# Attention steps: one fp32 exponential on ScalarE, every high part cast on VectorE, a quarter of the subtractions on GpSimd

## The chip, the cores and the metric

The program runs on the 8 cores of one Trainium2 chip, each with TensorE (PE), VectorE (DVE), ScalarE (ACT), GpSimd (POOL) and SyncE (SP, which only issues DMAs here). The time is that of the slowest core in microseconds of the device, the median of the runs. The cores do the same amount of work and don't exchange data.

## What is computed

A transformer block on `x` of 4 x 4096 x 1024 in fp32, cut to what matters here:

```python
xn = layernorm(x)
qkv = einsum('bnc,dc->bnd', xn, qkv_w) + qkv_b          # 16 heads of 64
attn = softmax(einsum('bhqd,bhkd->bhqk', q, k) * scale)
out = einsum('bhqk,bhkd->bhqd', attn, v)
x = x + (out @ proj_w.T + proj_b) + ffn(xn)             # 2 experts of 8, picked by token 0
```

Each core has one batch element's 4096 keys and half of its queries, 2048.

## The kernel before, in words

Matmuls run in bf16 with operands split in two: a high part (the fp32 value rounded to bf16) and a low part (what is left). The program has three stages: projection of K, Q and V with the layer norm (to some 990 us), attention (to some 3130 us), and the two expert layers with the output projection.

Attention goes through `NS` = 1024 steps `i`: 16 heads, 4 blocks of 512 queries in a head, and 16 steps a block, each of 256 keys (`NKP` = 16, `NBLK` = 64 blocks). A step makes the scores of 256 keys by 512 queries, transposed, so keys lie on the partitions, in two halves side by side: a tile of 128x1024.

- TensorE, `scores(i)`: four matmuls (lines 391 and 392) into score bank `ps_s[i % 2]`, once `p32` of step i-2 has been made (`s_p32`). In the loop behind `scores(i)` come `pv_hi(i-2)`, two matmuls of the values with `phi`, the high part of the exponentials (line 410), and after every fourth step `pv_lo`, which does four steps at once: eight half-wide matmuls with `plo`, the low part (line 425), and sixteen quarter-wide ones that sum the columns of `phi` and `plo` into `ps_c` (line 433). It ends with `s_BC`, which gives `phi` and `plo` buffers free (rings of 8).
- ScalarE, `exps(i)`: in an even step it reads the bank twice, for `phi` in bf16 (line 592) and for `p32`, the same in fp32 (line 596); in an odd step only for `p32`. There are 3 `p32` buffers (`p` in the trace), so step i waits for the subtraction of step i-3.
- VectorE: for each odd i, `cast_hi(i)` (line 852, `phi` from `p32`), then `split_lo(i-1)` and `split_lo(i)` (line 845, `plo = p32 - phi`).
- At the end of a block, behind `exps` of the next block's step 4, ScalarE's `evac` copies `ps_c` to `csb` (line 606) and half of `ps_a` to `ysb` (line 607); VectorE's `join` (line 862) adds the halves. Once in two heads (128 steps) come `z_inv`, `a_norm`, `a_hi` and `a_lo`, which normalise.
- GpSimd only issues DMAs in this stage: per block the store of the column sums `csb` (line 969), and per two heads a round through HBM that spreads and inverts them (lines 977 to 986). In the projection stage it squares 128x512 tiles (line 937).
- SyncE loads the next heads (`ld_qk`, `ld_v`) and stores results (`st_a`).

Each engine runs its instructions in the order in which they are written; semaphores tie them. This is the order in ScalarE's steps:

```python
scalar.wait_ge(s_S, i + 1)
if i % 2 == 0:
    ...
    scalar.activation(out=phi[i % PRING][:], in_=ps_s[i % 2][:], func=AF.Exp, ...)
if i >= 3:
    scalar.wait_ge(s_plo, i - 2)
scalar.activation(out=p32[i % 3][:], in_=ps_s[i % 2][:], func=AF.Exp, ...)
```

Of the kernel before, what the change touches and what calls it, by code (L numbers as in the profile page):

```python
# [22 lines left out]
NQB = NQ // 512  # L23
# [35 lines left out]
def build_nc():  # L59
# [42 lines left out]
    with g:  # L102
# [159 lines left out]
        s_p32 = sem("s_p32")  # L262
        s_plo = sem("s_plo")
        s_BC = sem("s_BC")
# [68 lines left out]
        def _(tensor):  # L333
# [62 lines left out]
            def pv_hi(i):  # L396
                h, kp, n = head_of(i), kp_of(i), i // NKP
                if i % 2 == 0:
                    tensor.wait_ge(s_phE, i // 2 + 1)
                else:  # L400
                    tensor.wait_ge(s_phC, i // 2 + 1)
# [107 lines left out]
        def _(scalar):  # L509
# [73 lines left out]
            def exps(i):  # L583
# [4 lines left out]
                scalar.wait_ge(s_S, i + 1)  # L588
                if i % 2 == 0:
# [27 lines left out]
            for i in range(NS):  # L617
                exps(i)
                if i % NKP == 4 and i >= NKP:
                    evac(i // NKP - 1)  # L620
                if i % (2 * SPH) == 22 and i >= 2 * SPH:
                    a_hi(i // (2 * SPH) - 1)
            evac(NBLK - 1)

# [19 lines left out]
        def _(vector):  # L644
# [192 lines left out]
            def split_lo(i):  # L837
                vector.wait_ge(s_p32, i + 1)
                if i % 2 == 0:
                    vector.wait_ge(s_phE, i // 2 + 1)  # L840
                    if i >= PRING:
                        vector.wait_ge(s_BC, (i - PRING) // G + 1)
                else:
                    vector.wait_ge(s_phC, i // 2 + 1)
                vector.tensor_tensor(out=plo[i % PRING][:], in0=p32[i % 3][:], in1=phi[i % PRING][:],  # L845
                                     op=ALU.subtract).then_inc(s_plo, 1)

            def cast_hi(i):
                vector.wait_ge(s_p32, i + 1)
                if i >= PRING:  # L850
                    vector.wait_ge(s_BC, (i - PRING) // G + 1)
                vector.tensor_copy(phi[i % PRING][:], p32[i % 3][:]).then_inc(s_phC, 1)  # L852

# [31 lines left out]

            for i in range(1, NS, 2):
                cast_hi(i)
                split_lo(i - 1)
                split_lo(i)
                if i % NKP == 5 and i >= NKP:  # L890
                    join(i // NKP - 1)
                if i >= 2 * SPH:
                    if i % (2 * SPH) == 13:
                        z_inv(i // (2 * SPH) - 1)
                    if i % (2 * SPH) == 19:
                        a_norm(i // (2 * SPH) - 1)
                    if i % (2 * SPH) == 25:
                        a_lo(i // (2 * SPH) - 1)
# [28 lines left out]
        def _(gpsimd):  # L927
# [31 lines left out]
            for n in range(NT):  # L959
# [4 lines left out]
                if 24 <= n + 6 < 56:  # L964
                    gather(n + 6)
            for n in range(NBLK):
                h, qb = divmod(n, NQB)
                gpsimd.wait_ge(s_cs, n + 1)
                gpsimd.dma_start(out=ZP_s[h, :, qb * 512:(qb + 1) * 512],  # L969
                                 in_=csb[n % 2][0:128:32, :]).then_inc(s_zp[n % 2], 16)  # L970
                if n % 8 == 7:
                    p = n // 8
                    for j in range(2):
                        gpsimd.wait_ge(s_zp[j], 64 * (p + 1))
                    if p >= 1:
                        gpsimd.wait_ge(s_zs, p)
                    gpsimd.dma_start(out=zt[:], in_=ZP_s[2 * p:2 * p + 2].rearrange(
                        "h a (p j) -> p h a j", j=16)).then_inc(s_zt, 16)
                    gpsimd.wait_ge(s_rz, p + 1)
                    gpsimd.dma_start(out=RZ_s[2 * p:2 * p + 2].rearrange("h (p j) -> p h j", j=16),  # L980
                                     in_=rz[:]).then_inc(s_rzs, 16)
                    gpsimd.wait_ge(s_rzs, 16 * (p + 1))
                    if p >= 1:
                        gpsimd.wait_ge(s_on, p)
                    for j in range(2):
                        gpsimd.dma_start(out=rzb[64 * j:64 * j + 64, :],
                                         in_=RZ_s[2 * p + j:2 * p + j + 1, :].broadcast_to([64, NQ])
                                         ).then_inc(s_rzb, 16)


        @blk.sync
        def _(sync):
# [147 lines left out]
            for h in range(1, H):  # L1140
                if h + 1 < H:
                    ld_qk(h + 1)
                    ld_v(h + 1)
                else:
                    sync.wait_ge(s_BC, (h * SPH) // G)
                    ld_xc(0)
                if h % 2 == 0:
                    st_a(h // 2 - 1)

            sync.wait_ge(s_BC, NS // G)  # L1150
            ld_xc(1)
# [120 lines left out]
```

## Time and profile before

| | |
|---|---|
| median of 3 runs | 3978.9 us (3978.48 to 3982.87) |
| the profiled execution | 4016.19 us, span of its slowest core 4014.6 us |
| spans of the cores | 3948.9 to 4014.6 us |
| granted TensorE clock, mean of a core | 0.971 to 0.991 |
| TensorE matmuls busy | 3677.9 us (92%) |
| VectorE busy | 2034.8 us (51%) |
| ScalarE busy | 1973.0 us (49%) |
| GpSimd busy | 214.9 us (5%) |

A core's span runs from its first to its last instruction; the profiled execution's own time is that of the whole program. Matmuls overlap in a pipeline, so a busy share of TensorE is not its rate. Rows of the timeline merge neighbours of one kind (x2), and their duration is then that of both.

### The profile page before, as it was taken

The page shows a single profiled execution, that of the slowest core. Times are in us where ns is not written, and L with a number is a line of the kernel's source. Part 1 is how long each engine was busy: PE and PEld are TensorE (multiplying, and loading weights), DVE is VectorE, ACT ScalarE, POOL GpSimd, SP SyncE. Part 2 cuts the span into 40 slices and gives each one's busy share as a digit, 9 for nine tenths or more (in the row PEclk, how much of TensorE's full clock was granted, in tenths as well). Part 3 has the DMA queues.
Part 4 walks back from the last instruction along what each step waited for, and adds up shares of the span by engine and source line. Part 5 has one row for each costly group of instructions (what it writes and reads, how often), then busy time and mean ns, then how long its engine had stood idle before and what let it go on. Part 6 is the DMA issues. An engine that isn't in the chain of part 4 may idle for free.

```text
span 4014.6 us, 56488 instructions; the slowest of 8 cores (3948.9 to 4014.6 us)
## 1 busy us (share of the span) xinstructions
PE 3677.9 (92%) x20068; PEld 1504.2 (37%) x20068; DVE 2034.8 (51%) x2168; ACT 1973.0 (49%) x2053; POOL 214.9 (5%) x236
## 2 busy tenths in 40 slices
PE   5899899999988888888888888888888989999999
PEld 2344344444333333333333333333333434444444
DVE  4443332332777777777777777777777311100000
ACT  2222211112777878777778787787787312200000
POOL 0232110000000000000000000000000000000000
PEclk9888899999999999999999999999999989999999
DMA  6488543334111012101110121011100343432201
GB/s 192 130 251 264 140 121 90 100 90 134 66 33 44 15 30 55 33 6 50 33 44 17 27 54 33 7 49 33 44 22 12 100 153 126 142 105 95 100 32 32
DMA packets 125154, 311.17 MB, mean 78 GB/s; under 512 B 16056, under 2 KB 65336, under 8 KB 109776
## 3 DMA queue, kind: packets, MB, share of 16 engines
q1 hardware_dynamic: 116304, 281.18, 23.5%
q0 software_dynamic: 8576, 26.37, 2.5%
q8 instruction: 168, 2.75, 0.3%
q14 instruction: 106, 0.87, 0.1%
HBM read 201.95 MB, written 105.55 MB: 77 GB/s over the span
## 4 chain that ended last, share of the span: by engine, by line
PE 72%; ACT 10%; issue 10%; DMA 4%; DVE 2%; SPq 1%; ACTq 0%; DVEq 0%; POOL 0%; POOLq 0%
PE ps_s L391 9%; ACT p L596 8%; PE ps_s L392 7%; PE ps_a L425 6%; PE ps_c L433 6%; PE ps_a L410 5%; PE ps_s L364 2%; PE ps_s L365 2%; PE ps_s L366 2%; PE ps_s L360 2%; PE ps_s L361 2%; PE ps_s L362 2%; PE ps_s L480 1%; PE ps_s L481 1%; PE ps_s L479 1%
## 5 line engine op out<-in xcount | busy, mean ns | idle before, releaser
L845 DVE TENSOR_TENSOR plo<-p,phi 128x1024 bf16<-128x1024 f32 x1024 | 1204.9, 1218 | 0.0
L596 ACT ACTIVATE p<-ps_s,nsh 128x1024 f32<-128x1024 f32 x1024 | 1097.9, 1111 | 11.2 <-DVE plo L845 3.2
L391 PE MATMUL ps_s<-qab,kst 128*128 128x512 bf16 x2048 | 779.0, 380 | 228.0 <-ACT p L596 227.4
L592 ACT ACTIVATE phi<-ps_s,nsh 128x1024 bf16<-128x1024 f32 x512 | 569.5, 1112 | 438.3 <-PE ps_s L392 437.4
L392 PE MATMUL ps_s<-qcd,kst 128*128 128x512 bf16 x2048 | 776.8, 379 | 0.0
L852 DVE CAST phi<-p 128x1024 bf16<-128x1024 f32 x512 | 355.2, 694 | 549.8 <-ACT p L596 544.8
L410 PE MATMUL ps_a<-phi,vh 128*128 128x512 bf16 x2048 | 610.1, 379 | 2.0 <-DVE phi L852 2.0
L391 PEld LDWEIGHTS ps_s<-qab,kst 128*128 128x128 bf16 x2048 | 198.6, 97 | 665.5 <-issue 494.6
L410 PEld LDWEIGHTS ps_a<-phi,vh 128*128 128x128 bf16 x2048 | 194.4, 98 | 252.9 <-issue 34.9
L425 PE MATMUL ps_a<-plo,vh 128*64 128x512 bf16 x2048 | 270.0, 385 | 0.0
L433 PE MATMUL ps_c<-phi,ones 128*32 128x512 bf16 x2048 | 267.5, 382 | 0.0
L433 PE MATMUL ps_c<-plo,ones 128*32 128x512 bf16 x2048 | 267.5, 382 | 0.0
L392 PEld LDWEIGHTS ps_s<-qcd,kst 128*128 128x128 bf16 x2048 | 199.3, 97 | 173.1 <-issue 2.2
L904 DVE TENSOR_TENSOR hbl<-g,hbh 128x512 bf16<-128x512 f32 x64 | 44.3, 693 | 308.8 <-ACT g L634 308.8
L364 PE MATMUL ps_s<-xh,wkh 128*128 128x512 bf16 x296 | 119.3, 403 | 46.6 <-DVE xl L690 46.6
L425 PEld LDWEIGHTS ps_a<-plo,vh 128*64 128x64 bf16 x2048 | 94.0, 109 | 161.1 <-issue 108.5
L937 POOL TENSOR_TENSOR sq<-ehi 128x512 bf16<-128x512 bf16 x96 | 114.4, 1200 | 642.0 <-ACT ehi L549 471.0
L433 PEld LDWEIGHTS ps_c<-phi,ones 128*32 128x32 bf16 x2048 | 83.1, 95 | 161.4 <-issue 105.5
L969 POOL DMA_DIRECT2D ZP_s<-csb x64 | 36.6, 572 | 1983.2 <-ACT csb L606 1983.2
L921 DVE SCALAR_TENSOR_TENSOR outb<-ps_s,bias_all,xr 128x512 f32<-128x512 f32 x16 | 12.0, 751 | 228.5 <-PE ps_s L489 228.5
L518 ACT ACTIVATE eoh<-wst 128x1024 bf16<-128x1024 f32 x40 | 42.2, 1056 | 166.6 <-DMA wst<-W,idxw 65.4
L549 ACT ACTIVATE ehi<-ps_s,bqk_sb 128x512 bf16<-128x512 f32 x56 | 38.1, 681 | 171.6 <-PE ps_s L366 171.6
(227 smaller groups left out, 4630.7 us busy)
## 6 DMA issues: line engine op xcount, KB each, us to landing
xn<-xN SPq DMA_DIRECT2D x32, 512.0 KB, 6.6
xt<-xT SPq DMA_DIRECT2D x16, 1024.0 KB, 14.7
V_s<-vt SPq DMA_DIRECT2D x16, 1024.0 KB, 5.7
vh<-V_s SPq DMA_DIRECT2D x16, 1024.0 KB, 12.2
wst<-wblk SPq DMA_DIRECT2D x24, 512.0 KB, 4.9
WH_s<-eoh SPq DMA_DIRECT2D x40, 256.0 KB, 4.3
WL_s<-eol SPq DMA_DIRECT2D x40, 256.0 KB, 5.1
KH_s<-ehi SPq DMA_DIRECT2D x64, 128.0 KB, 3.9
```

Source lines behind the costliest of these rows:

```text
L360: tensor.matmul(dst, a[:, ci, ts], hi[:, ci], start=(ci == 0), stop=False)
L364: tensor.matmul(dst, hi[:, ci], a[:, ci], start=(ci == 0), stop=False)
L391: tensor.matmul(dst, kk, qab[h % 2][:, qb * 512:(qb + 1) * 512], start=True, stop=False)
L392: op = tensor.matmul(dst, kk, qcd[h % 2][:, qb * 512:(qb + 1) * 512], start=False, stop=True)
L410: tensor.matmul(ps_a[n % 2][:], vh[h % 2][:, 2 * kp + j], phi[i % PRING][:, j * 512:(j + 1) * 512], start=(kp == 0 and j == 0), stop=(kp = ...
L425: tensor.matmul(ps_a[n % 2][64 * j:64 * j + 64, :], vh[h % 2][:, 2 * kp + j, 0:64], plo[i % PRING][:, j * 512:(j + 1) * 512], start=False, ...
L433: op = tensor.matmul(ps_c[q:q + 32, :], ones32[:], src[i % PRING][:, j * 512:(j + 1) * 512], start=(kp == 0), stop=(kp == NKP - 1), tile_p ...
L592: scalar.activation(out=phi[i % PRING][:], in_=ps_s[i % 2][:], func=AF.Exp, scale=0.125, bias=shift).then_inc(s_phE, 1)
L596: scalar.activation(out=p32[i % 3][:], in_=ps_s[i % 2][:], func=AF.Exp, scale=0.125, bias=shift).then_inc(s_p32, 1)
L845: vector.tensor_tensor(out=plo[i % PRING][:], in0=p32[i % 3][:], in1=phi[i % PRING][:], op=ALU.subtract).then_inc(s_plo, 1)
L852: vector.tensor_copy(phi[i % PRING][:], p32[i % 3][:]).then_inc(s_phC, 1)
L937: gpsimd.tensor_tensor(out=sq[m % 4][:], in0=ehi[m % 4][:], in1=ehi[m % 4][:], op=ALU.mult).then_inc(s_sq, 1)
```

## The change

ScalarE makes one exponential a step, `p32` in fp32. VectorE casts `phi` from it in every step. The subtraction of every step whose number divides by four moves from VectorE to GpSimd, with a semaphore of its own; VectorE does the other three. `p32` has four buffers instead of three. ScalarE's two copies at a block's end are apart, behind steps 4 and 7, with `join` behind step 8 instead of 5; `a_hi`, `a_norm` and `a_lo` come 6 steps later. The DMAs of the column sums go from GpSimd's queue to SyncE's.

```diff
+XRING = 4
+def phi_by_act(i):
+    return False
+def sub_by_pool(i):
+    return i % 4 == 0
+def count(pick, i):
+    full, rest = divmod(i + 1, 4)
+    return full * sum(pick(j) for j in range(4)) + sum(pick(j) for j in range(rest))
...
-        p32 = [sb(f"p32{i}", o, [128, 1024], F32) for i, o in enumerate((24, 28, 56))]
+        p32 = [sb(f"p32{i}", o, [128, 1024], F32) for i, o in enumerate((24, 28, 56, 196))]
...
             def pv_lo(gr):
-                tensor.wait_ge(s_plo, i0 + G)
+                tensor.wait_ge(s_ploD, count(sub_by_dve, i0 + G - 1))
+                tensor.wait_ge(s_ploP, count(sub_by_pool, i0 + G - 1))
...
             def exps(i):
-                if i % 2 == 0:
+                if phi_by_act(i):
...
-                if i >= 3:
-                    scalar.wait_ge(s_plo, i - 2)
-                scalar.activation(out=p32[i % 3][:], in_=ps_s[i % 2][:], func=AF.Exp,
+                if i >= XRING:
+                    if sub_by_pool(i - XRING):
+                        scalar.wait_ge(s_ploP, count(sub_by_pool, i - XRING))
+                    else:
+                        scalar.wait_ge(s_ploD, count(sub_by_dve, i - XRING))
+                scalar.activation(out=p32[i % XRING][:], in_=ps_s[i % 2][:], func=AF.Exp,
...
                 if i % NKP == 4 and i >= NKP:
-                    evac(i // NKP - 1)
+                    evac_sums(i // NKP - 1)
+                if i % NKP == 7 and i >= NKP:
+                    evac_half(i // NKP - 1)
...
-            for i in range(1, NS, 2):
-                cast_hi(i)
-                split_lo(i - 1)
-                split_lo(i)
-                if i % NKP == 5 and i >= NKP:
+            for i in range(NS):
+                if cast_by_dve(i):
+                    cast_hi(i)
+                if sub_by_dve(i):
+                    split_lo(i)
+                if i % NKP == 8 and i >= NKP:
                     join(i // NKP - 1)
...
-            for n in range(NBLK):
-                h, qb = divmod(n, NQB)
-                gpsimd.wait_ge(s_cs, n + 1)
-                gpsimd.dma_start(out=ZP_s[h, :, qb * 512:(qb + 1) * 512],
...
+            for i in range(0, NS, 4):
+                gpsimd.wait_ge(s_phC, count(cast_by_dve, i))
+                if i >= PRING:
+                    gpsimd.wait_ge(s_BC, (i - PRING) // G + 1)
+                gpsimd.tensor_tensor(out=plo[i % PRING][:], in0=p32[i % XRING][:], in1=phi[i % PRING][:],
+                                     op=ALU.subtract).then_inc(s_ploP, 1)
...
+            def st_zp(n):
+                h, qb = divmod(n, NQB)
+                sync.wait_ge(s_cs, n + 1)
+                sync.dma_start(out=ZP_s[h, :, qb * 512:(qb + 1) * 512],
+                               in_=csb[n % 2][0:128:32, :]).then_inc(s_zp[n % 2], 16)
...
+            for n in range(NBLK):
+                h, qb = divmod(n, NQB)
+                if qb == 0 and 1 <= h < H - 1:
                     ld_qk(h + 1)
                     ld_v(h + 1)
...
+                if n >= 8 and n % 8 == 3:
+                    st_a(n // 8 - 1)
+                st_zp(n)
...
+                if n % 8 == 7:
+                    z_round(n // 8)
```

How the order moves, first on VectorE, steps 50 to 53 before (`p_132` to `p_134` are the `p32` buffers, `phi_137` and up the ring of high parts, `plo_145` and up that of low parts):

```order
L852 CAST phi_140<-p_132 128x1024
L845 TENSOR_TENSOR plo_147<-p_134,phi_139 128x1024
L845 TENSOR_TENSOR plo_148<-p_132,phi_140 128x1024
L852 CAST phi_142<-p_134 128x1024
L845 TENSOR_TENSOR plo_149<-p_133,phi_141 128x1024
L845 TENSOR_TENSOR plo_150<-p_134,phi_142 128x1024
```

and steps 52 to 55 of the changed kernel (`p_132` to `p_135`, `phi_138` and up, `plo_146` and up):

```order
L888 CAST phi_142<-p_132 128x1024
L888 CAST phi_143<-p_133 128x1024
L881 TENSOR_TENSOR plo_151<-p_133,phi_143 128x1024
L888 CAST phi_144<-p_134 128x1024
L881 TENSOR_TENSOR plo_152<-p_134,phi_144 128x1024
L888 CAST phi_145<-p_135 128x1024
L881 TENSOR_TENSOR plo_153<-p_135,phi_145 128x1024
```

A subtraction now reads the `phi` that the instruction just ahead of it writes; before, only every second one read VectorE's own cast, and another subtraction stood between. The missing `plo_150` is GpSimd's.

On ScalarE, around the copies at a block's end, steps 51 to 53 before:

```order
L596 ACTIVATE p_132<-ps_s,nsh 128x1024
L592 ACTIVATE phi_141<-ps_s,nsh 128x1024
L596 ACTIVATE p_133<-ps_s,nsh 128x1024
L606 ACTIVATE csb_153<-ps_c 128x512
L607 ACTIVATE ysb_135<-ps_a 64x512
L596 ACTIVATE p_134<-ps_s,nsh 128x1024
```

and steps 51 to 56 of the changed kernel:

```order
L626 ACTIVATE p_135<-ps_s,nsh 128x1024
L626 ACTIVATE p_132<-ps_s,nsh 128x1024
L633 ACTIVATE csb_154<-ps_c 128x512
L626 ACTIVATE p_133<-ps_s,nsh 128x1024
L626 ACTIVATE p_134<-ps_s,nsh 128x1024
L626 ACTIVATE p_135<-ps_s,nsh 128x1024
L640 ACTIVATE ysb_136<-ps_a 64x512
L626 ACTIVATE p_132<-ps_s,nsh 128x1024
```

Three exponentials stand between the two copies, and no exponential into `phi` is left.

## Rows read from the trace of the kernel before

**Rows 1.** One line's instructions: ScalarE's exponentials into `p`, with first and last start.
```profile
L596 ACT ACTIVATE p<-ps_s,nsh x1024: 1105/1113/1138, 993.8 to 3129.8; 128x1024 f32<-128x1024 f32 x171
```

**Rows 2.** Stretches: us; busy PE, PEld, DVE, ACT, POOL; clock, DMA share, GB/s.
```profile
2012.60:2020.70 8.10, 7.41 (x50) 2.90 (x48) 6.47 (x7) 6.25 (x6) 0.00 (x0) 1.00 0.00 1
```

**Rows 3.** Timeline, TensorE, the same group: start us, us, engine, line, idle before.
```profile
2012.89 0.38 PE L392 MATMUL ps_s<-qcd,kst 128*128 128x512 bf16 x1
2013.11 0.59 PE L410 MATMUL ps_a<-phi,vh 128*128 128x512 bf16 x2
...
2014.40 0.59 PE L410 MATMUL ps_a<-phi,vh 128*128 128x512 bf16 x2
...
2015.69 0.38 PE L391 MATMUL ps_s<-qab,kst 128*128 128x512 bf16 x1 [0.69 <-ACT p L596]
```

**Rows 4.** Timeline, ScalarE, the same group.
```profile
2013.42 1.11 ACT L592 ACTIVATE phi<-ps_s,nsh 128x1024 bf16<-128x1024 f32 x1 [1.48 <-PE ps_s L392]
2014.44 2.11 ACT L596 ACTIVATE p<-ps_s,nsh 128x1024 f32<-128x1024 f32 x2
...
2021.52 1.11 ACT L592 ACTIVATE phi<-ps_s,nsh 128x1024 bf16<-128x1024 f32 x1 [1.53 <-PE ps_s L392]
```

**Rows 5.** Waits, 1000 to 3000 us: total us, times, longest.
```profile
ACT phi L592 <- PE ps_s L392: 409.4, 399, 2.4
...
PE ps_s L391 <- ACT p L596: 209.2, 298, 1.0
...
POOL RZ_s L980 <- DVE rz L873: 72.7, 6, 12.3
```

**Rows 6.** Timeline, VectorE, the same group.
```profile
2012.63 0.69 DVE L852 CAST phi<-p 128x1024 bf16<-128x1024 f32 x1
2013.24 2.35 DVE L845 TENSOR_TENSOR plo<-p,phi 128x1024 bf16<-128x1024 f32 x2
2016.72 0.69 DVE L852 CAST phi<-p 128x1024 bf16<-128x1024 f32 x1 [1.13 <-ACT p L596]
```

**Rows 7.** Groups of instructions, VectorE, 1000 to 3000 us: busy us, mean ns.
```profile
L845 DVE TENSOR_TENSOR plo<-p,phi 128x1024 bf16<-128x1024 f32 x958 | 1127.2, 1218 | 0.0
L852 DVE CAST phi<-p 128x1024 bf16<-128x1024 f32 x479 | 332.3, 694 | 508.7 <-ACT p L596 503.8 <-PE ps_c L433 4.0
...
L878 DVE TENSOR_TENSOR ob<-ob,rzb 128x2048 f32<-128x2048 f32 x7 | 16.0, 2285 | 0.4 <-DMA rzb<-RZ_s 0.4
```

**Rows 8.** Timeline, VectorE, a reduce and the reciprocal that waits for it.
```profile
1292.44 0.36 DVE L870 TENSOR_REDUCE zs<-zt 128x32 f32<-128x128 f32 x1
1292.91 0.35 DVE L873 RECIPROCAL rz<-zs 128x32 f32<-128x32 f32 x1
```

**Rows 9.** One line's instructions: GpSimd's squares, ns min/median/max.
```profile
L937 POOL TENSOR_TENSOR sq<-ehi x96: 1037/1040/3084, 55.4 to 946.9; 128x512 bf16<-128x512 bf16 x96
```

**Rows 10.** Timeline, GpSimd, squares in the projection stage.
```profile
252.98 1.06 POOL L937 TENSOR_TENSOR sq<-ehi 128x512 bf16<-128x512 bf16 x1
...
441.34 3.03 POOL L937 TENSOR_TENSOR sq<-ehi 128x512 bf16<-128x512 bf16 x1 [2.22 <-ACT ehi L549]
455.07 1.04 POOL L937 TENSOR_TENSOR sq<-ehi 128x512 bf16<-128x512 bf16 x1 [10.70 <-ACT ehi L549]
```

**Rows 11.** Timeline, VectorE, at the same places.
```profile
253.09 2.04 DVE L648 SCALAR_TENSOR_TENSOR eol<-wst,eoh 128x1024 bf16<-128x1024 f32 x1 [0.91 <-ACT eoh L518]
...
438.14 5.33 DVE L675 TENSOR_TENSOR xt<-xt,bc 128x2048 f32<-128x2048 f32 x2
...
450.80 1.23 DVE L648 SCALAR_TENSOR_TENSOR eol<-wst,eoh 128x1024 bf16<-128x1024 f32 x1 [0.28 <-ACT eoh L518]
...
454.98 0.75 DVE L703 SCALAR_TENSOR_TENSOR elo<-ps_s,bqk_sb,ehi 128x512 bf16<-128x512 f32 x1 [2.35 <-ACT ehi L549]
```

**Rows 12.** Timeline of all engines, a cast beside GpSimd's DMA instruction.
```profile
1281.01 0.95 POOL L977 DMA_DIRECT2D zt<-ZP_s  x1 [8.20 <-DMA ZP_s<-csb]
...
1281.45 1.00 DVE L852 CAST phi<-p 128x1024 bf16<-128x1024 f32 x1 [1.13 <-ACT p L596]
```

More of the change, by code:

```diff
@@ L31, with cast_by_dve, sub_by_dve @@
 PRING = 8
+XRING = 4
 NPC = 64
+def phi_by_act(i):
[5 more added lines that the diff above has]
+    return full * sum(pick(j) for j in range(4)) + sum(pick(j) for j in range(rest))
+def cast_by_dve(i):
+    return not phi_by_act(i)
+def sub_by_dve(i):
+    return not sub_by_pool(i)
 def chunk_tiles(c):
@@ L262, in build_nc @@
         s_p32 = sem("s_p32")
-        s_plo = sem("s_plo")
+        s_ploD = sem("s_ploD")
+        s_ploP = sem("s_ploP")
         s_BC = sem("s_BC")
@@ L397, in pv_hi @@
                 h, kp, n = head_of(i), kp_of(i), i // NKP
-                if i % 2 == 0:
-                    tensor.wait_ge(s_phE, i // 2 + 1)
+                if phi_by_act(i):
+                    tensor.wait_ge(s_phE, count(phi_by_act, i))
                 else:
-                    tensor.wait_ge(s_phC, i // 2 + 1)
+                    tensor.wait_ge(s_phC, count(cast_by_dve, i))
                 if i % SPH == 0:
@@ L588, in exps @@
                 scalar.wait_ge(s_S, i + 1)
-                if i % 2 == 0:
+                if phi_by_act(i):
                     if i >= PRING:
@@ L619, in _ @@
                 if i % NKP == 4 and i >= NKP:
-                    evac(i // NKP - 1)
-                if i % (2 * SPH) == 22 and i >= 2 * SPH:
+                    evac_sums(i // NKP - 1)
+                if i % NKP == 7 and i >= NKP:
+                    evac_half(i // NKP - 1)
+                if i % (2 * SPH) == 28 and i >= 2 * SPH:
                     a_hi(i // (2 * SPH) - 1)
-            evac(NBLK - 1)
+            evac_sums(NBLK - 1)
+            evac_half(NBLK - 1)
             def gelu(m):
@@ L837, in split_lo @@
             def split_lo(i):
-                vector.wait_ge(s_p32, i + 1)
-                if i % 2 == 0:
-                    vector.wait_ge(s_phE, i // 2 + 1)
+                if phi_by_act(i):
+                    vector.wait_ge(s_p32, i + 1)
+                    vector.wait_ge(s_phE, count(phi_by_act, i))
                     if i >= PRING:
@@ L843, in split_lo @@
                 else:
-                    vector.wait_ge(s_phC, i // 2 + 1)
-                vector.tensor_tensor(out=plo[i % PRING][:], in0=p32[i % 3][:], in1=phi[i % PRING][:],
-                                     op=ALU.subtract).then_inc(s_plo, 1)
+                    vector.wait_ge(s_phC, count(cast_by_dve, i))
+                vector.tensor_tensor(out=plo[i % PRING][:], in0=p32[i % XRING][:], in1=phi[i % PRING][:],
+                                     op=ALU.subtract).then_inc(s_ploD, 1)
             def cast_hi(i):
@@ L851, in cast_hi @@
                     vector.wait_ge(s_BC, (i - PRING) // G + 1)
-                vector.tensor_copy(phi[i % PRING][:], p32[i % 3][:]).then_inc(s_phC, 1)
+                vector.tensor_copy(phi[i % PRING][:], p32[i % XRING][:]).then_inc(s_phC, 1)
             def join(n):
@@ L894, in _ @@
                         z_inv(i // (2 * SPH) - 1)
-                    if i % (2 * SPH) == 19:
+                    if i % (2 * SPH) == 25:
                         a_norm(i // (2 * SPH) - 1)
-                    if i % (2 * SPH) == 25:
+                    if i % (2 * SPH) == 31:
                         a_lo(i // (2 * SPH) - 1)
@@ L965, in _ @@
                     gather(n + 6)
-            for n in range(NBLK):
-                h, qb = divmod(n, NQB)
-                gpsimd.wait_ge(s_cs, n + 1)
-                gpsimd.dma_start(out=ZP_s[h, :, qb * 512:(qb + 1) * 512],
[L970 to L988, printed above, removed]
+            for i in range(0, NS, 4):
[4 more added lines that the diff above has]
+                                     op=ALU.subtract).then_inc(s_ploP, 1)
         @blk.sync
@@ L1139, in _, with z_round @@
                 sync.dma_start(out=w1l[k][:], in_=WL_s[k]).then_inc(s_w1, 16)
-            for h in range(1, H):
-                if h + 1 < H:
+            def st_zp(n):
[3 more added lines that the diff above has]
+                               in_=csb[n % 2][0:128:32, :]).then_inc(s_zp[n % 2], 16)
+            def z_round(p):
+                for j in range(2):
+                    sync.wait_ge(s_zp[j], 64 * (p + 1))
+                if p >= 1:
+                    sync.wait_ge(s_zs, p)
+                sync.dma_start(out=zt[:], in_=ZP_s[2 * p:2 * p + 2].rearrange(
+                    "h a (p j) -> p h a j", j=16)).then_inc(s_zt, 16)
+                sync.wait_ge(s_rz, p + 1)
+                sync.dma_start(out=RZ_s[2 * p:2 * p + 2].rearrange("h (p j) -> p h j", j=16),
+                               in_=rz[:]).then_inc(s_rzs, 16)
+                sync.wait_ge(s_rzs, 16 * (p + 1))
+                if p >= 1:
+                    sync.wait_ge(s_on, p)
+                for j in range(2):
+                    sync.dma_start(out=rzb[64 * j:64 * j + 64, :],
+                                   in_=RZ_s[2 * p + j:2 * p + j + 1, :].broadcast_to([64, NQ])
+                                   ).then_inc(s_rzb, 16)
+            for n in range(NBLK):
+                h, qb = divmod(n, NQB)
+                if qb == 0 and 1 <= h < H - 1:
                     ld_qk(h + 1)
                     ld_v(h + 1)
-                else:
+                if qb == 0 and h == H - 1:
                     sync.wait_ge(s_BC, (h * SPH) // G)
                     ld_xc(0)
[L1147 to L1151, printed above, removed]
+                if n >= 8 and n % 8 == 3:
+                    st_a(n // 8 - 1)
+                st_zp(n)
+                if n == NBLK - 1:
+                    sync.wait_ge(s_BC, NS // G)
+                    ld_xc(1)
+                if n % 8 == 7:
+                    z_round(n // 8)
             st_a(DC - 1)
             sync.wait_ge(s_ast, 32 * DC)
-            sync.wait_ge(s_plo, NS)
+            sync.wait_ge(s_ploD, count(sub_by_dve, NS - 1))
+            sync.wait_ge(s_ploP, count(sub_by_pool, NS - 1))
             for k in range(2):
```

10 lines of the change are left out of this document (6 added, 4 removed).

## The prediction

> **What bounds the kernel now.** I read the steps' pace first, then one group of four steps on each engine, then who waits for whom. The exponentials into `p` start at 993.8 us and the last at 3129.8 us, 1024 of them [rows 1]: 2136.0/1023 = 2.088 us a step, 8.35 us for four steps. Everything outside this stage (some 1,880 us) is touched only by who issues a few DMAs.
>
> A group without evictions lasts 8.10 us; in it VectorE is busy 6.47 us, ScalarE 6.25 us, and the granted clock is 1.00 [rows 2]. TensorE: the last score matmul of a step starts at 2012.89 and what follows at 2013.11, 0.215 us for a matmul (the two decimals give 0.22), so 0.86 us for a step's four score matmuls and 0.43 for its two high-part value matmuls. The pair that starts at 2014.40 has streamed at 2014.83, and the next scores start only at 2015.69, released by ScalarE's `p` [rows 3]. So TensorE stands 0.86 us in the group, and its own work is 8.10 - 0.86 = 7.24 us, of which four times 1.29 us is scores and high part and 7.24 - 5.16 = 2.08 us the `pv_lo` block. ScalarE in the same group: a `phi` exponential at 2013.42, two `p` exponentials from 2014.44 for 2.11 us, and its next cycle of this kind starts 8.10 us later; before the `phi` one it stood 1.48 us, waiting for scores [rows 4]. Over 2,000 us ScalarE waited 409.4 us for scores and TensorE 209.2 us for `p` [rows 5]. **The bound is this exchange:** two score banks, and every second step a bank is read twice, over 2.1 us, before it is free. No engine is full. VectorE shows no wait on the path: three operations, 3.0 us, every two steps [rows 6].
>
> **The change, part by part.**
>
> *ScalarE.* 512 `phi` exponentials go. Each holds it 2014.44 - 2013.42 = 1.02 us [rows 4], 522 us in all, and a bank is then read once a step, 1.11 us. The exchange stops binding: from the last score matmul's start to the exponential's start are 2013.42 - 2012.89 = 0.53 us, then 1.11 us, then 2015.69 - 2015.55 = 0.14 us (2015.55 is 2014.44 + 1.11) [rows 3, 4]: 1.78 us. TensorE meanwhile has 0.22 + 0.43 + 0.86 + 0.43 = 1.94 us of other work. If nothing else bound, a group would take 7.24 us.
>
> *VectorE.* It casts every step (512 more at 0.694 us) and subtracts in three of four (256 fewer at 1.218 us) [rows 7]. By busy time this is 4 x 0.694 + 3 x 1.218 = 6.43 us a group, as before. But order matters: now each subtraction reads the cast just ahead of it and waits for VectorE's own semaphore. The one such pair in the trace is the reduce at 1292.44 for 0.36 and the reciprocal at 1292.91: 0.11 us between [rows 8]. Two subtractions back to back take 2.35 us, so the next one starts 1.13 us behind the first. A cast with its subtraction therefore takes 0.69 + 0.11 + 1.13 = 1.94 us (unrounded), and three of them 5.81 us. Bounds of the 0.11: zero, and 0.20.
>
> *GpSimd.* 256 subtractions of 128x1024 arrive. The trace has GpSimd's two-input operation on 128x512 alone, median 1.040 us, minimum 1.037 [rows 9]; twice as many columns give 2.08 us. Bounds: 1.9 us, if a part of 1.04 is paid once an instruction, and 4.16 us, if bytes count, for `p` is fp32 and `sq` reads bf16. I take 2.08, since that row is the nearest kind and VectorE's two-input forms cost the same per column there at fp32. The Trainium skill, "GPSIMD Engine Reference", section "Elementwise — side-by-side cycle accounting", gives 4497 ns for 2048 columns of fp32; half of that is an estimate of 2.25 us, and the total would be 4158 us instead of 4114. No row here has such an operation at fp32.
>
> *The two engines exclude each other.* This decides the case. GpSimd at 252.98 takes 1.06 us, and VectorE's `eol` operation that starts 0.11 us behind takes 2.04 us [rows 10, 11] where its fellows alone take 1.23: it ended at 255.13, so ran from 253.90, when GpSimd was 0.14 us from its end. The other way: GpSimd at 441.34 took 3.03 instead of 1.04 us; it ended at 444.37, 0.90 us after a VectorE pair on two SBUF operands that ended at 443.47 [rows 10, 11], so it ran 1.04 us from just before that end. But where VectorE reads PSUM and one SBUF tile (`elo`, 454.98), GpSimd beside it takes 1.04 [rows 10, 11]. So a lock: both tiles in SBUF on both sides, and they run one after the other, with some 0.13 us overlap of the tails. The subtractions are such. The cast is one too by another row: beside GpSimd's DMA instruction at 1281.01, the cast begun at 1281.45 took 1.00 us, not 0.69 [rows 12]. That partner is no elementwise operation, so this step is weaker. The Trainium skill, "SBUF — State Buffer", section "Who interferes with whom", lists cast among the operations that can hold the pair shared with GpSimd; by it the cast waits, as I take it, and by a reading of [rows 12] as a matter of DMA instructions alone it would not (a rival below).
>
> *A group, then.* GpSimd starts after cast(4k): 0.26 us behind its end (VectorE's cast starts 2016.72 - 2016.55 = 0.17 us after `p` ends [rows 4, 6]; GpSimd's 455.07 is 0.09 behind VectorE's 454.98 on the same ScalarE result [rows 10, 11]). VectorE's next operation, cast(4k+1), could be ready first, 0.61 us after the start of cast(4k) (2012.63 to 2013.24 [rows 6]). It needs `p`(4k+1). From the end of cast(4k-3): 0.15 to TensorE, 0.43 value matmuls, 2.08 `pv_lo`, 0.86 scores, 0.43, then scores to exponential 0.65 + 0.53, 1.11 exponential, 0.17: 6.41 us. VectorE in that time: 0.11 + 1.13, two steps of 1.94, then cast(4k) 0.69 and GpSimd's 0.26: 6.07 us. GpSimd gets there 0.34 us ahead, and cast(4k+1) is locked out. Length: 0.69 + 0.26 + (2.08 - 0.13) + 5.81 = 8.71 us. Per 128 steps `a_norm` and `a_lo` (2.29 us [rows 7], and as wide a form again) and the reciprocal pair add 5.3 us, 0.17 a group; the join reads PSUM and lies beside GpSimd. **8.88 us**, against 8.35: 0.53 x 256 = +135 us.
>
> *Evictions apart.* Two of 0.6 us on ScalarE, no longer one block of 1.2: the group with them cost 16 x 2.088 - 3 x 8.10 = 9.1 us [rows 1, 2], up to 1.0 us in 16 steps, some 60 us in all. That gain is not added: each eviction holds `p` back 0.6 us, and ScalarE now has 4 x 1.02 = 4.1 us of work in 8.88. If VectorE were free the gain would show in TensorE's 7.24.
>
> *Fourth buffer.* An exponential may run four ahead of its subtraction. `p`(4k+4) waits for GpSimd's one, which ends 0.69 + 0.26 + 2.08 = 3 us after cast(4k) begins: hidden by three further steps, unless GpSimd takes over some 7 us.
>
> *Column-sum DMAs to SP.* 64 stores and 8 rounds leave GpSimd. SP then stands in each round for `rz`, 12 us [rows 5], with the next head's loads behind it; these are needed 64 steps, 130 us, later. Price zero; uncovered it would be that 12 us, eight times.
>
> The sum: the profiled execution took 4016.2 us, 37.3 above the median of 3978.9, so by it 4151; against the median **4114 us**.
>
> **Rivals.**
> 1. *No exclusion for these forms.* VectorE would need 0.61 + 5.81 + 0.15 + 0.17 = 6.74 us a group, TensorE 7.24, with 0.1 for evictions 7.34: 3979 - 1.01 x 256 = 3720 us. Against it: [rows 10, 11]. Chance 0.06.
> 2. *Casts run beside GpSimd, subtractions don't.* 0.69 + 0.11 us less a group: 8.08, so 3909 us. For it: [rows 12] shows a DMA instruction only. Chance 0.08.
> 3. *VectorE gets in first.* Once cast(4k+1) is ahead of GpSimd, it stays so: VectorE then takes 1.95 + 1.13 + 2 x 1.94 + 0.61 = 7.57 us between the same two casts, and `p` needs 6.41. A group is 0.61 + 0.69 - 0.13 + 1.95 + 1.13 + 2 x 1.94 + 0.17 = 8.29 us: 3963 us. The 0.34 us margin speaks against it, and evictions, which make `p` late, bring the first order back. Chance 0.09, half of it over 0.2% faster, the rest mixtures.
> 4. *GpSimd paid by bytes.* 2.08 us more a group: 4646 us. Chance 0.05.
> The edit not doing what it says is excluded by the order of instructions.
>
> **Numbers.** Forecast 0.72: slower by 3.4%. The range: below, rival 3 whole (3963, so 3960); above, 2.5 us for GpSimd, 4114 + 0.42 x 256 = 4222, and 4240 with the own wait at 0.13. It leaves out rivals 1, 2 and 4. A measurement of this kernel tells 0.2% from nothing. Slower: 0.72 + 0.05 + 0.02 of the mixtures = 0.79; same 0.03; faster 0.06 + 0.08 + 0.04 = 0.18.
>
> **What would show it.** TensorE's high-part matmuls idle on VectorE's `phi`, 1.6 us a group, 420 us in all; ScalarE's wait for `p` gone from TensorE. Mean of the casts well above 0.694, GpSimd's subtractions 2.1 us with nothing beside them but casts that last 2 us and more. Wrong, if casts stay at 0.69, if the step is under 2.05 us, or if GpSimd's operation isn't near 2.1.

## The result and the profile after

The changed kernel takes 4097.3 us, the kernel before 3980.9 us beside it (medians of 4 runs each). The ratio is 1.0296, 95% interval 1.0268 to 1.0324: slower by 3.0%, 116 us. Forecast were 4114 us and +135. In some runs half of the cores had a lower granted clock and took longer; where a kernel's median holds such runs, the time of its undisturbed profiled execution is given, marked "profiled".

The pace of the steps, as in [rows 1], and GpSimd's new line, with ns min/median/max and first and last start:

```profile
L626 ACT ACTIVATE p<-ps_s,nsh x1024: 1102/1114/1119, 975.9 to 3223.6; 128x1024 f32<-128x1024 f32 x171
```
```profile
L1007 POOL TENSOR_TENSOR plo<-p,phi x256: 2122/2127/2508, 977.9 to 3221.9; 128x1024 bf16<-128x1024 f32 x128
```

The exponentials go from 975.9 to 3223.6 us: 2247.7/1023 = 2.197 us a step, 8.79 us for four, where they were 8.35. The stage is 112 us longer, so nearly the whole difference is here. Between the two profiled executions the difference is only 80 us (4016.19 and 4096.41): outside the stage the kernel before took some 31 us more in its profile, at a granted clock of 0.91 up to 700 us against 0.95 in the changed kernel's. From 1000 to 3000 us the clock was 1.00 in both. GpSimd's subtraction takes 2.12 us.

Groups of VectorE and GpSimd from 1000 to 3000 us, as in [rows 7] (busy us, mean ns, idle before), and below them the waits, as in [rows 5]:

```profile
L888 DVE CAST phi<-p 128x1024 bf16<-128x1024 f32 x911 | 928.3, 1021 | 96.8 <-ACT p L626 95.0 <-issue 0.8
L881 DVE TENSOR_TENSOR plo<-p,phi 128x1024 bf16<-128x1024 f32 x683 | 890.7, 1304 | 73.8 <-DVE phi L888 3.2
...
L1007 POOL TENSOR_TENSOR plo<-p,phi 128x1024 bf16<-128x1024 f32 x228 | 496.3, 2177 | 1508.6 <-DVE phi L888 1508.6
```
```profile
ACT p L626 <- PE ps_s L418: 919.9, 781, 4.2
...
PE ps_a L436 <- DVE phi L888: 295.4, 254, 2.9
...
DVE phi L888 <- ACT p L626: 95.0, 149, 1.0
```

The cast's mean is 1021 ns where it was 694, the subtraction's 1304 where it was 1218. TensorE no longer waits for ScalarE's `p`; it waits for VectorE's `phi`. ScalarE waits 920 us. VectorE, which waited 504 us for `p` in such a stretch, waits 95.

One group on VectorE, as in [rows 6], and GpSimd beside it:

```profile
2021.26 0.69 DVE L888 CAST phi<-p 128x1024 bf16<-128x1024 f32 x1
2022.55 2.27 DVE L888 CAST phi<-p 128x1024 bf16<-128x1024 f32 x1 [0.60 <-ACT p L626]
2024.93 1.22 DVE L881 TENSOR_TENSOR plo<-p,phi 128x1024 bf16<-128x1024 f32 x1
2026.07 0.69 DVE L888 CAST phi<-p 128x1024 bf16<-128x1024 f32 x1
2026.86 1.23 DVE L881 TENSOR_TENSOR plo<-p,phi 128x1024 bf16<-128x1024 f32 x1
2028.00 0.69 DVE L888 CAST phi<-p 128x1024 bf16<-128x1024 f32 x1
2028.79 1.23 DVE L881 TENSOR_TENSOR plo<-p,phi 128x1024 bf16<-128x1024 f32 x1
2029.94 0.69 DVE L888 CAST phi<-p 128x1024 bf16<-128x1024 f32 x1
```
```profile
2022.15 2.12 POOL L1007 TENSOR_TENSOR plo<-p,phi 128x1024 bf16<-128x1024 f32 x1 [6.55 <-DVE phi L888]
2030.83 2.13 POOL L1007 TENSOR_TENSOR plo<-p,phi 128x1024 bf16<-128x1024 f32 x1 [6.55 <-DVE phi L888]
```

Cast(4k) ends at 2021.95 and GpSimd starts at 2022.15. Cast(4k+1) starts at 2022.55 by its record and ends at 2024.82. If it ran its 0.69 us, it ran from 2024.13, 0.14 us before GpSimd's end at 2024.27. So the record of a locked-out instruction counts the wait as busy time. Then come three pairs of cast and subtraction, 1.93 us each, until the next cast(4k) at 2029.94, 8.68 us after the first. TensorE shows the other side of it, as in [rows 3]:

```profile
2023.11 0.38 PE L417 MATMUL ps_s<-qab,kst 128*128 128x512 bf16 x1
2023.32 0.38 PE L418 MATMUL ps_s<-qcd,kst 128*128 128x512 bf16 x1
2024.97 0.59 PE L436 MATMUL ps_a<-phi,vh 128*128 128x512 bf16 x2 [1.27 <-DVE phi L888]
...
2027.46 0.39 PE L417 MATMUL ps_s<-qab,kst 128*128 128x512 bf16 x1
```

TensorE stands from the scores' end to 2024.97, when cast(4k+1) is there. In the whole stage 221 casts take over 1 us, most of them 2.1 to 2.3. In the other 35 of 256 groups VectorE's cast gets in first, and the subtraction behind it is what waits:

```profile
1316.71 0.69 DVE L888 CAST phi<-p 128x1024 bf16<-128x1024 f32 x1
1317.51 2.96 DVE L881 TENSOR_TENSOR plo<-p,phi 128x1024 bf16<-128x1024 f32 x1
```

### The profile page after: what moved, and what is told of

Its sections match the earlier page's. It is cut to its first block, busy times and chain, and to the rows that moved or that the text cites. A ratio compares the mean times of both kernels' runs of the same rounds, so it can differ in the third digit from the quotient of the medians.

```text
span 4094.9 us, 55978 instructions; the slowest of 8 cores (4074.1 to 4094.9 us)
## 1 busy us (share of the span) xinstructions
PE 3617.3 (88%) x20068; PEld 1490.7 (36%) x20068; DVE 2501.7 (61%) x2424; ACT 1497.6 (37%) x1541; POOL 710.7 (17%) x396
## 4 chain that ended last, share of the span: by engine, by line
PE 52%; DVE 21%; issue 13%; DMA 7%; ACT 6%; SPq 1%; DVEq 1%; ACTq 0%; POOL 0%; POOLq 0%
DVE phi L888 16%; ACT p L626 5%; PE ps_a L452 4%; PE ps_c L460 4%; PE ps_a L436 4%; PE ps_s L417 3%; PE ps_s L418 3%; DVE plo L881 2%; PE ps_s L390 1%; PE ps_s L391 1%; PE ps_s L392 1%; PE ps_s L386 1%; PE ps_s L388 1%; PE ps_s L387 1%; PE ps_s L507 1%
## 5 line engine op out<-in xcount | busy, mean ns | idle before, releaser
L626 ACT ACTIVATE p<-ps_s,nsh 128x1024 f32<-128x1024 f32 x1024 | 1139.6, 1115 | 1034.2 <-PE ps_s L418 1032.5
L888 DVE CAST phi<-p 128x1024 bf16<-128x1024 f32 x1024 | 1042.9, 1021 | 111.9 <-ACT p L626 109.7
L881 DVE TENSOR_TENSOR plo<-p,phi 128x1024 bf16<-128x1024 f32 x768 | 1001.8, 1304 | 83.1 <-DVE phi L888 3.6
L436 PE MATMUL ps_a<-phi,vh 128*128 128x512 bf16 x2048 | 611.3, 380 | 334.9 <-DVE phi L888 332.8
L1007 POOL TENSOR_TENSOR plo<-p,phi 128x1024 bf16<-128x1024 f32 x256 | 556.9, 2175 | 1734.4 <-DVE phi L888 1734.4
L436 PEld LDWEIGHTS ps_a<-phi,vh 128*128 128x128 bf16 x2048 | 176.6, 97 | 654.6 <-issue 524.4
L684 DVE SCALAR_TENSOR_TENSOR eol<-wst,eoh 128x1024 bf16<-128x1024 f32 x40 | 50.5, 1262 | 115.0 <-ACT eoh L545 115.0
L739 DVE SCALAR_TENSOR_TENSOR elo<-ps_s,bqk_sb,ehi 128x512 bf16<-128x512 f32 x56 | 41.7, 745 | 124.2 <-ACT ehi L576 124.0
L386 PE MATMUL ps_s<-wvh,xh 128*128 128x512 bf16 x288 | 110.4, 383 | 6.1 <-DVE wvl L684 6.1
```

Of the source, the lines that this page charges most:

```text
L386: tensor.matmul(dst, a[:, ci, ts], hi[:, ci], start=(ci == 0), stop=False)
L626: scalar.activation(out=p32[i % XRING][:], in_=ps_s[i % 2][:], func=AF.Exp, scale=0.125, bias=shift).then_inc(s_p32, 1)
L881: vector.tensor_tensor(out=plo[i % PRING][:], in0=p32[i % XRING][:], in1=phi[i % PRING][:], op=ALU.subtract).then_inc(s_ploD, 1)
L888: vector.tensor_copy(phi[i % PRING][:], p32[i % XRING][:]).then_inc(s_phC, 1)
L1007: gpsimd.tensor_tensor(out=plo[i % PRING][:], in0=p32[i % XRING][:], in1=phi[i % PRING][:], op=ALU.subtract).then_inc(s_ploP, 1)
```

## The experiments

The theory, A: GpSimd's subtraction and VectorE's casts and subtractions exclude each other, so their times add up to the group. Rival B: VectorE's own longer chain is the cost, and GpSimd runs beside it. Rival C: the evictions' new place or the moved DMAs are the cost.

| kernel | us | ratio (95%) | group, us |
|---|---|---|---|
| before | 3980.9 | 1 | 8.35 |
| changed | 4097.3 | 1.0296 (1.0268 to 1.0324) | 8.79 |
| all subtractions on VectorE | 3913.3, profiled | 0.9801 (0.9725 to 0.9877) | 8.07 |
| GpSimd's subtraction left out | 3742.5, profiled | | 7.38 |
| GpSimd on half the columns | 3867.4 | 0.9679 (0.9606 to 0.9752) | 7.87 |
| GpSimd writes only | 3878.0, profiled | | 7.89 |
| two of four on GpSimd | 4127.0 | 1.0371 (1.0354 to 1.0388) | 8.93 |
| changed, evictions together | 4090.6, profiled | 1.0293 (1.0259 to 1.0326) | 8.81 |
| before, evictions apart | 3945.4, profiled | 0.9905 (0.9878 to 0.9932) | 8.20 |
| changed, distance three | 4005.6, profiled | | 8.45 |
| all VectorE, cast ahead | 3844.7 | 0.9657 (0.9636 to 0.9678) | 7.81 |
| that, distance three | 3737.3, profiled | 0.9361 (0.9345 to 0.9378) | 7.36 |
| that, one high part in four on ScalarE | 3708.9 | 0.9319 (0.9300 to 0.9338) | 7.33 |

The group is four times the mean step between the first and the last exponential into `p`. Ratios are to the kernel before, run beside each. The kernels with GpSimd's subtraction left out, with GpSimd on half the columns and with GpSimd writing only leave low parts out, so they are for measuring and not for use.

### All subtractions on VectorE

```diff
 def sub_by_pool(i):
-    return i % 4 == 0
+    return False
...
-            for i in range(0, NS, 4):
-                gpsimd.wait_ge(s_phC, count(cast_by_dve, i))
...
-                gpsimd.tensor_tensor(out=plo[i % PRING][:], in0=p32[i % XRING][:], in1=phi[i % PRING][:],
...
```

> The changed kernel, with all subtractions on VectorE. Theory A (GpSimd's subtraction and VectorE's casts and subtractions exclude each other): a group of four steps is 4 x 1.94 us plus 0.17 for the normalising and 0.15 for the join, 8.08 us against 8.79 us now, so 0.71 x 256 = 180 us less: about 3915 us, under the kernel before too. Casts back at 0.69 us, subtractions at 1.22. Rival B (VectorE's own longer chain, a cast in every step and a subtraction that waits for it, is the cost, and GpSimd runs beside it): VectorE gets 256 x 1.13 us more, so slower than 4097, up to 4390 us. Rival C (evictions apart and column-sum DMAs on the other queue are the cost): 4097 us.

Profiled 3913.3 us, a group of 8.07 us where 8.08 was worked out. VectorE does a third more subtractions, and the kernel is 184 us faster than the changed one and, with a ratio of 0.9801, faster than the one before as well. B said slower, C said no change: both fall as the main cause. What is left of B is that VectorE's chain now sets the pace itself, which the cast a step ahead, below, shows. Its VectorE (timeline) runs without a gap, one pair each 1.93 us, of which 0.10 us is the wait for its own cast (ends 2014.52, subtraction at 2014.62):

```profile
2013.83 0.69 DVE L887 CAST phi<-p 128x1024 bf16<-128x1024 f32 x1
2014.62 1.23 DVE L880 TENSOR_TENSOR plo<-p,phi 128x1024 bf16<-128x1024 f32 x1
2015.76 0.69 DVE L887 CAST phi<-p 128x1024 bf16<-128x1024 f32 x1
```

### GpSimd's subtraction left out

```diff
-                tensor.wait_ge(s_ploP, count(sub_by_pool, i0 + G - 1))
+                tensor.wait_ge(s_ploP, 2)
...
-                        scalar.wait_ge(s_ploP, count(sub_by_pool, i - XRING))
+                        scalar.wait_ge(s_phC, count(cast_by_dve, i - XRING))
...
-            for i in range(0, NS, 4):
-                gpsimd.wait_ge(s_phC, count(cast_by_dve, i))
...
-                gpsimd.tensor_tensor(out=plo[i % PRING][:], in0=p32[i % XRING][:], in1=phi[i % PRING][:],
-                                     op=ALU.subtract).then_inc(s_ploP, 1)
+            gpsimd.wait_ge(s_p32, 1)
+            for k in (0, 4):
+                gpsimd.memset(plo[k][:], 0.0).then_inc(s_ploP, 1)
```

> The changed kernel without GpSimd's subtraction: in one step of four nobody subtracts, and the low parts of those steps are zero, so a quarter of the low-part work's input is missing; every matmul and all else stays. Theory A: VectorE needs 0.61 + 5.81 + 0.15 + 0.17 = 6.74 us a group, TensorE 7.24, so TensorE sets the pace: 7.3 to 7.5 us a group, 3720 to 3770 us, the clock still 1.00. Rivals B and C: nothing on the path is gone, 4097 us.

Profiled 3742.5 us: 355 us less than the changed kernel, for 256 operations of 2.127 us, 545 us in all, on an engine that otherwise only issues DMAs. Two thirds of GpSimd's time lay on the path, and it is no more than that because TensorE's own work now sets the pace. One row of stretches (busy PE, PEld, DVE, ACT, POOL; clock) shows TensorE without a gap, at the granted clock of 1.00, as in [rows 2]:

```profile
2000.00:2029.00 29.00, 29.00 (x194) 11.67 (x192) 25.55 (x30) 18.76 (x19) 0.00 (x0) 1.00 0.05 17
```

### GpSimd on half the columns

```diff
+            for k in (0, 4):
+                gpsimd.memset(plo[k][:, 512:1024], 0.0)
...
-                gpsimd.tensor_tensor(out=plo[i % PRING][:], in0=p32[i % XRING][:], in1=phi[i % PRING][:],
+                gpsimd.tensor_tensor(out=plo[i % PRING][:, 0:512], in0=p32[i % XRING][:, 0:512], in1=phi[i % PRING][:, 0:512],
```

> The changed kernel with GpSimd's subtraction on 512 of the 1024 columns; the low parts of the other 512 are zero in those steps. Theory A: the operation takes 1.06 to 1.10 us instead of 2.13, each us of it is a us of the group, so a group is 8.79 - 1.05 = 7.74 us and the time 3825 us; if TensorE's pace comes in, up to 3860. Casts behind cast(4k) then take about 1.2 us in place of 2.1 to 2.3. Rivals B and C: 4097 us.

3867.4 us, 230 us less, a group of 7.87 us. Expected was 3825 (at most 3860), so this missed by 42 us, and by 7 us the most that was allowed. About half of it is the operation, 1.157 us and not 1.06 to 1.10:

```profile
L1010 POOL TENSOR_TENSOR plo<-p,phi x256: 1152/1157/1583, 984.8 to 2993.0; 128x512 bf16<-128x512 f32 x128
```

2.127 for 1024 columns and 1.157 for 512 make 0.97 us for 512 columns and 0.19 us for the instruction. The operation is 0.97 us shorter and the group 0.92 us, so nearly each us of the one is a us of the other. The 231 casts that are locked out take 1.31 us in the median, where they took 2.1 to 2.3. Of the 0.13 us by which the group is over the expected 7.74, 0.08 is the operation's; the rest stays open.

### GpSimd writes only

```diff
-                gpsimd.tensor_tensor(out=plo[i % PRING][:], in0=p32[i % XRING][:], in1=phi[i % PRING][:],
-                                     op=ALU.subtract).then_inc(s_ploP, 1)
+                for k in range(3):
+                    op = gpsimd.memset(plo[i % PRING][:], 0.0)
+                    if k < 2:
+                        gpsimd.drain()
+                op.then_inc(s_ploP, 1)
```

> The changed kernel with three memsets of the same low-part tile by GpSimd, one after the other, in place of its subtraction: it reads nothing from SBUF, and those low parts are zero. Theory A in the form that the lock is of reading and writing together: whatever VectorE operation starts beside a memset is stretched until it ends; by the form that VectorE's second input and GpSimd's inputs are what collide, only casts are stretched, and subtractions beside a memset stay at 1.22 us. The length of a memset isn't known: by 1024 columns between 0.3 and 1.1 us each. Time between 3725 and 4097 us. Rivals B and C: 4097 us.

Profiled 3878.0 us. The memsets and VectorE's two lines (ns min/median/max):

```profile
L1008 POOL MEMSET plo<- x768: 951/952/1906, 989.7 to 3006.8; 128x1024 bf16 x192
```
```profile
L881 DVE TENSOR_TENSOR plo<-p,phi x768: 1224/1225/1227, 991.3 to 3009.3; 128x1024 bf16<-128x1024 f32 x192
```
```profile
L888 DVE CAST phi<-p x1024: 629/689/1547, 988.9 to 3008.5; 128x1024 bf16<-128x1024 f32 x171
```

Three memsets in a row take up 3.45 us, longer than the subtraction, and not one of the 768 subtractions is stretched: 1224 to 1227 ns. Casts go up to 1547 ns. So this is the second form: a GpSimd operation that only writes leaves VectorE's two-input subtraction alone and excludes its cast. It settles the weak step of the prediction too, since here the partner of the cast is an ordinary GpSimd operation and no DMA instruction. It agrees with the Trainium skill, "SBUF — State Buffer", section "Who interferes with whom", by which a two-input VectorE instruction collides with a GpSimd instruction that reads SBUF and not with one that only writes it.

### Two of four on GpSimd

```diff
 def sub_by_pool(i):
-    return i % 4 == 0
+    return i % 2 == 0
...
-            for i in range(0, NS, 4):
+            for i in range(0, NS, 2):
```

> The changed kernel with two of four subtractions on GpSimd. Theory A: the engines' sum per two steps is, if VectorE's cast is locked out, 0.69 + 0.20 + 2.00 + 1.94 = 4.83 us, so 9.66 + 0.17 a group and 4360 us; if VectorE's second cast gets in first, 0.61 + 0.56 + 2.00 + 1.13 = 4.30, so 8.77 and about 4090 us. In no case faster than 4080. Rival B (GpSimd runs beside, VectorE's chain is the cost): 256 subtractions less for VectorE at 1.24 us, 3780 us.

4127.0 us, ratio 1.0371 (1.0354 to 1.0388). VectorE loses another 256 subtractions and the kernel still gets slower. Of A's two cases it is the second, for which about 4090 us was expected: the cast of the odd step gets in first, GpSimd waits 0.26 us for it (2.38 instead of 2.12), and then the subtraction is locked out, 448 of the 512 times:

```profile
2014.02 1.28 DVE L888 CAST phi<-p 128x1024 bf16<-128x1024 f32 x2
2015.40 2.97 DVE L881 TENSOR_TENSOR plo<-p,phi 128x1024 bf16<-128x1024 f32 x1
2018.30 1.28 DVE L888 CAST phi<-p 128x1024 bf16<-128x1024 f32 x2
```
```profile
2014.90 2.38 POOL L1007 TENSOR_TENSOR plo<-p,phi 128x1024 bf16<-128x1024 f32 x1 [1.89 <-DVE phi L888]
2019.18 2.38 POOL L1007 TENSOR_TENSOR plo<-p,phi 128x1024 bf16<-128x1024 f32 x1 [1.89 <-DVE phi L888]
```

A pair of steps is 4.28 us there, against 4.30 worked out; the mean group is 8.93 us and not 8.77, so some 0.2 us a group beside the regular pairs stays open.

### Evictions together, and apart in the kernel before

```diff
                 if i % NKP == 4 and i >= NKP:
                     evac_sums(i // NKP - 1)
-                if i % NKP == 7 and i >= NKP:
                     evac_half(i // NKP - 1)
```

> The changed kernel with the two copies at a block's end together again behind step 4. Theory A: VectorE and GpSimd set the pace, ScalarE has 4.1 us of work in 8.8, so at most the order in one group of four changes: 4090 to 4110 us, as now (4097). Rival C (the evictions' new place costs or gives something in the changed kernel): 30 us or more away from 4097, on either side.

Ratio 1.0293 (1.0259 to 1.0326), beside the changed kernel's own 1.0296: the evictions' place makes no difference there, and rival C falls for this part. The other way round, in the kernel before:

```diff
-            def evac(n):
+            def evac_sums(n):
...
                 if i % NKP == 4 and i >= NKP:
-                    evac(i // NKP - 1)
+                    evac_sums(i // NKP - 1)
+                if i % NKP == 7 and i >= NKP:
+                    evac_half(i // NKP - 1)
...
-                if i % NKP == 5 and i >= NKP:
+                if i % NKP == 9 and i >= NKP:
                     join(i // NKP - 1)
```

> The kernel before with nothing changed but the evictions: the two copies at a block's end apart (behind steps 4 and 7), join, a_hi, a_norm and a_lo moved accordingly. Theory: the exchange of scores and double exponentials sets the pace there, the groups with both copies cost 1.0 us more than others, and apart they cost about half: 64 x 0.5 = 30 us less, so 3950 us. If nothing: 3980. If the later join holds up the value bank, slower than 3980.

Ratio 0.9905 (0.9878 to 0.9932), 38 us less by the ratio, group 8.20 us. So the new place is a gain of its own, where some 30 us were expected. In the changed kernel it brings nothing; there ScalarE waits 920 us for scores in 2,000 us and is not on the path.

### The changed kernel at a distance of three

`LA` is the number of steps by which TensorE's `pv_hi` stands behind its `scores`.

```diff
-LA = 2
+LA = 3
```

> The changed kernel, GpSimd's subtraction and all, with the high part multiplied three steps behind the scores instead of two. Theory A: p(4k+1) is then there before GpSimd asks, so cast(4k+1) gets in ahead of GpSimd, and a group is 0.61 + 0.69 - 0.13 + 2.00 + 1.13 + 2 x 1.94 + 0.17 = 8.35 us: 3980 to 4010 us. The exclusion stays: casts or the subtraction behind them are stretched by 1.9 us once a group. Rival (the distance was the cost and GpSimd beside it is nearly free): 3740 to 3850 us, as without GpSimd.

Profiled 4005.6 us, 92 less than the changed kernel, group 8.45 us. GpSimd's median is now 2.384 us, so more often than not VectorE's cast gets in first (in 192 of the 256 groups; their length is 8.14 us in the median):

```profile
L1007 POOL TENSOR_TENSOR plo<-p,phi x256: 2122/2384/2634, 977.0 to 3136.6; 128x1024 bf16<-128x1024 f32 x128
```

The greater distance, and with it the order in which the two take turns, is worth some 90 us. The exclusion stays, and the kernel is still some 25 us over the one before.

### The cast a step ahead, distance two and three

Both kernels have all subtractions on VectorE, as above. The second has `LA = 3` as well.

```diff
-            for i in range(NS):
-                if cast_by_dve(i):
+            for i in range(NS + 1):
+                if i < NS and cast_by_dve(i):
                     cast_hi(i)
-                if sub_by_dve(i):
-                    split_lo(i)
+                if i >= 1:
+                    split_lo(i - 1)
+                if i == NS:
+                    break
```

> All subtractions on VectorE (as in the all-VectorE kernel, 3913 us), and the cast of step i stands ahead of the subtraction of step i-1, so no operation reads what the one just ahead of it wrote. Theory A says VectorE's chain sets the pace there, 4 x 1.94 us a group, and the wait for its own cast is 0.09 of it plus what two operations in a row would overlap: 4 x (0.61 + 1.13) + 0.32 = 7.3 us a group, near TensorE's 7.24, so at best 3740 us; but TensorE asks for a cast only two steps behind its scores, and a cast that stands behind a late subtraction costs it up to 0.3 us a step, so I put 3850 us. Rival B2 (the pace is set by TensorE's two steps of distance alone, whatever VectorE's order): 3913 us.

> The same, and TensorE multiplies the high part three steps behind its scores instead of two (LA = 3). Theory A with the distance as the second limit: VectorE's 7.3 us and TensorE's 7.24 us a group both hold, 7.35 us, so 3740 us, as the kernel whose GpSimd subtraction was left out (3742 us), but with all the work done. Rival: VectorE's operations cost what they cost and the distance doesn't matter: the time of the cast-ahead kernel at distance two.

> The kernel with every subtraction on VectorE, the cast a step ahead and TensorE three steps behind, in five rounds for an interval: 3724 us in its profiled run, so a ratio of 0.934 to the kernel before.

3844.7 us at distance two, and 3737.3 us, profiled, at three (ratio 0.9361, 0.9345 to 0.9378; 3723.7 us in another profiled execution). Rival B2 falls: with the distance unchanged the order alone gives some 69 us. So does the rival for the second step: the distance gives another 107 us. In VectorE's timeline at distance three the wait for its own cast is gone, 0.61 us from a cast's start to the next subtraction, 1.13 to the next cast; and TensorE has no gap in a stretch of 29 us (columns as above):

```profile
2013.27 1.22 DVE L880 TENSOR_TENSOR plo<-p,phi 128x1024 bf16<-128x1024 f32 x1
2014.40 0.69 DVE L887 CAST phi<-p 128x1024 bf16<-128x1024 f32 x1
2015.01 1.22 DVE L880 TENSOR_TENSOR plo<-p,phi 128x1024 bf16<-128x1024 f32 x1
2016.14 0.69 DVE L887 CAST phi<-p 128x1024 bf16<-128x1024 f32 x1
```
```profile
2000.00:2029.00 29.00, 29.00 (x196) 11.79 (x192) 28.75 (x34) 19.03 (x19) 0.00 (x0) 1.00 0.12 38
```

### One high part in four on ScalarE

```diff
 def phi_by_act(i):
-    return False
+    return i % 4 == 3
```

> The same with one high part in four made by ScalarE as a second exponential (steps 4k+3). VectorE then has 7.3 - 0.6 us a group and ScalarE 5.1. If TensorE's 7.24 us is what is left, nothing moves: 3715 to 3725 us. If VectorE is still part of the pace, up to 20 us less; if the twice-read score bank stops TensorE as in the kernel before, 3740 us or more.

3708.9 us, two runs, ratio 0.9319 (0.9300 to 0.9338) against 0.9361 without it. That is some 15 us less, which fits the case in which VectorE was still a small part of the pace; above it was busy for 28.75 of 29 us. This is the fastest kernel found, 271 us under the one before by the ratio, with all the work done and nothing on GpSimd.

## Why the prediction came out right

**The bound before** was right. With the second exponential gone, ScalarE hardly ever holds TensorE again: in the whole changed kernel TensorE waits once for `p`, 2.8 us. Where TensorE has no gap in the stretches shown, a group takes 7.36 to 7.38 us, against 7.34 worked out for TensorE with its evictions.

**The exclusion** was right and decided the sign. It was read from two squares in another stage; here locked-out casts last 2.1 to 2.3 us. Leaving the operation out (3742 us) comes near rival 1's 3720, and doing it on VectorE gives 3913.

**The cast as a party to it** rested on a DMA instruction's neighbour and was called weaker. The stretched casts beside GpSimd's subtraction and beside memsets show it; rival 2 falls.

**Who gets in first** was right: GpSimd in 221 groups of 256. Its margin was put at 0.34 us and is 0.40 in the group above (2022.15 to 2022.55). Rival 3's order exists in 35 groups, five at the stage's start and four or five every 128 steps, where normalising comes in. It falls back to the first order each time. The kernel with a distance of three comes near it, with that order in 192 groups: 4005.6 us, where rival 3 had 3963 for all of them.

**The sum** was 8.88 us a group and measured 8.79; +135 us and measured +116. Term by term: a regular group 8.71 and 8.68; GpSimd 2.08 and 2.12; its start behind the cast 0.26 and 0.20; cast with subtraction 1.94 and 1.93. What is left, 0.17 for normalising, measured 0.11, and the groups in which VectorE gets in first are shorter (8.15 us in the median) and follow just there, which is the likely reason. The 2.08 was near by luck, as two errors met in it: the half-width kernel shows that 0.19 us are paid once an instruction, which doubling counts twice, and that with fp32 in, 512 columns take 1.157 us, not the 1.040 of bf16 [rows 9]. Half of the 4497 ns that the Trainium skill has for 2048 columns of fp32 ("GPSIMD Engine Reference", section "Elementwise — side-by-side cycle accounting") is an estimate of 2.25 us, and the measurement decides: 2.12 to 2.13.

**TensorE's wait for `phi`** was put at 420 us; the whole trace has 332.8 us. A matmul's record lasts 0.38 us where the next one starts 0.22 us behind it, so each recorded wait shows some 0.16 us less than it costs: 1.27 us in the group above, but 1.43 from 2023.54, when the next was due, to 2024.97. With 285 waits that makes some 380 us. About half of what is left of the 420 is the group, which was put 0.09 us too long.

**Costs of nothing:** for the evictions apart this is shown. The moved DMAs and the fourth buffer were not tried by themselves; with all three kept, the all-VectorE kernel met its worked-out time within 2 us, which leaves them little.

## What to carry to other kernels

Before moving elementwise work to GpSimd, look in the trace for a GpSimd operation beside a VectorE one of the same kind of operands, and see if either is stretched. If so, for such instructions the two are one engine: price the move by the sum of both, and since GpSimd takes 2.12 us for what VectorE does in 1.22, it loses. VectorE also pays where an instruction reads the result of the one just ahead of it: a cast and its subtraction took 1.93 us so, and 1.74 with another instruction between. Casting a step ahead and taking the product one step later gave 176 us here with no work removed.

## What was not expected of the hardware

- A locked-out instruction's record starts when it is issued and its duration holds the wait: 2.27 us for a cast that takes 0.69. VectorE's busy share went from 51% to 61%, and some 390 of the 467 us more are such waiting.
- GpSimd's memset of 128x1024 bf16 takes 0.952 us, and three in a row leave 768 of 768 subtractions at 1224 to 1227 ns while casts reach 1547 ns: the exclusion depends on what is read, not only on who runs.
- GpSimd's subtraction on fp32 and bf16: 1.157 us for 512 columns, 2.127 us for 1024.
